# Router in nine steps, and half passes of keys and values in split rows, in a cross-attention and expert layer

**Trace summary.** How to read it: one execution, slowest core, us unless ns; L and a number is a source line. 1 busy time by engine, 2 the same in 40 slices (tenths; PEclk the granted TensorE clock), 3 DMA queues, 4 the chain that set the end, 5 groups by cost and what they waited for, 6 DMA issues and landing times.

```text
span 493.2 us, 10607 instructions
## 1 busy us (share of the span) xinstructions
PE 465.9 (94%) x3657; PEld 398.4 (81%) x3657; DVE 308.1 (62%) x890; ACT 229.9 (47%) x860; POOL 148.7 (30%) x163
## 2 busy tenths in 40 slices
PE   6999999999999999999998989988996999999995
PEld 6587887788888788878886877877885999999994
DVE  3788876667997777898677896957561223222221
ACT  2567655555646655656554554531441233233221
POOL 3576422226322236322234222241141011111101
PEclk9999999999999999999999999998997999999998
DMA  8934878675000000000001005038967999999960
GB/s 240 289 99 137 251 254 287 224 232 179 2 2 1 1 13 33 1 2 1 2 1 44 1 2 194 1 129 261 380 203 271 369 362 349 357 313 323 349 239 19
DMA packets 62469, 79.13 MB, mean 160 GB/s; under 512 B 6155, under 2 KB 54734, under 8 KB 62417
## 3 DMA queue, kind: packets, MB, share of 16 engines
q1 hardware_dynamic: 60592, 74.19, 46.3%
q0 software_dynamic: 1728, 4.23, 2.3%
q10 hardware_dynamic: 96, 0.04, 0.0%
HBM read 55.99 MB, written 22.99 MB: 160 GB/s over the span
## 4 chain that ended last, share of the span: by engine, by line
PE 78%; DVE 11%; issue 3%; DMA 3%; POOL 2%; ACT 2%; SPq 0%; DVEq 0%; POOLq 0%
PE ps_acc L839 10%; PE ps_a L764 8%; PE ps_acc L982 8%; PE ps_c L992 6%; PE ps_s L982 6%; PE ps_d L750 6%; PE ps_b L774 6%; PE ps_b L992 6%; PE ps_s L817 5%; PE ps_c L871 4%; PE ps_b L858 3%; PE ps_c L858 2%; DMA rows_list<-stage,pos_i 2%; PE ps_s L810 2%; PE ps_b L728 1%
## 5 line engine op out<-in xcount | busy, mean ns | idle before, releaser
L655 POOL TENSOR_TENSOR probs<-probs,recip 128x512 f32<-128x512 f32 x64 | 67.3, 1052 | 186.9 <-DVE recip L1715 186.8
L1172 ACT ACTIVATE probs<-ps_s,nmax 128x128 f32<-128x128 f32 x256 | 90.3, 365 | 62.3 <-DVE nmax L1701 62.3
L839 PE MATMUL ps_acc<-wout_split,oT 128*128 128x256 f32 x384 | 54.3, 291 | 6.3 <-DVE oT L1735 6.3
L839 PEld LDWEIGHTS ps_acc<-wout_split,oT 128*128 128x128 f32 x384 | 47.7, 190 | 10.8 <-DVE oT L1735 7.9
L685 POOL DMA_INDIRECT out_dram<-y_sb,xs_sb x20 | 19.8, 990 | 117.2 <-DVE y_sb L1775 116.3
L1692 DVE TENSOR_REDUCE rowmax<-ps_s 128x4 f32<-128x512 f32 x64 | 43.9, 686 | 16.5 <-PE ps_s L817 14.5
L764 PE MATMUL ps_a<-x_split,wq_split 128*128 128x512 f32 x192 | 52.1, 406 | 0.4 <-DVE x_split L1327 0.4
L1172 ACT ACTIVATION_READ_ACCUMULATOR probs<-ps_s,nmax 128x1 f32 x256 | 52.3, 204 | 0.0
L1260 ACT ACTIVATE hT<-ps_acc,b_cur 128x128 f32<-128x128 f32 x80 | 22.7, 369 | 60.8 <-PE ps_acc L982 56.1
L982 PE MATMUL ps_acc<-xsT,w_sb 128*128 128x128 f32 x320 | 42.2, 296 | 2.0 <-DVE xsT L1672 2.0
L982 PEld LDWEIGHTS ps_acc<-xsT,w_sb 128*128 128x128 f32 x320 | 41.6, 211 | 3.0 <-DVE att_cur L1559 1.6
(11 more groups left out here) (247 smaller groups left out, 787.6 us busy)
## 6 DMA issues: line engine op xcount, KB each, us to landing
w_sb<-in_L_ffn_W_dram SPq DMA_DIRECT2D x40, 1024.0 KB, 8.0
rows_list<-filling SPq DMA_DIRECT2D x8, 2210.0 KB, 9.7
xs_sb<-rows_list SPq DMA_DIRECT2D x21, 130.0 KB, 4.3
b_sb<-in_L_ffn_b_dram SPq DMA_DIRECT2D x20, 128.0 KB, 9.0
x_sb<-in_x_dram SPq DMA_DIRECT2D x4, 512.0 KB, 6.7
ctx_sb<-in_ctx_dram SPq DMA_DIRECT2D x4, 384.0 KB, 4.0
wq_raw<-in_L_xattn_Wq_dram SPq DMA_DIRECT2D x2, 512.0 KB, 6.9
wout_raw<-in_L_xattn_Wout_dram SPq DMA_DIRECT2D x1, 1024.0 KB, 11.1
```

The costliest lines, as they stand in the source:

```text
L655: pool.tensor_tensor(part, part, over(recip[:, half, :], 2, P), ALU.mult).then_inc(probs_ready, 1)
L839: ins = pe.matmul(ps_acc[:, b * D:(b + 1) * D], oT[:, o, b * P:(b + 1) * P], wout_split[:, w, hp, :], start=(hp == 0 and b % 2 == 0 and i ...
L1172: ins = act.activation(probs[n % 2][:, half * GT + b, :], ps_s[:, half * GP + b * P:half * GP + (b + 1) * P], ACT.Exp, bias=nmax[:, half, ...
```

**Timings so far.**

- median of 3 runs: 496.62 us (495.91 to 497.52)
- profiled execution, its own time: 494.95 us
- its span: 493.2 us
- busy: TensorE / VectorE / ScalarE / POOL: 465.9 / 308.1 / 229.9 / 148.7 us
- mean granted TensorE clock: 0.987
- 160 to 200 us (attention): TensorE / VectorE busy: 40.00 / 29.03 of 40 us
- 260 to 300 us (last group): TensorE / VectorE busy: 35.90 / 33.10 of 40 us
- 330 to 340 us: TensorE busy, clock: 7.76 of 10 us, 0.85
- 370 to 380 us: TensorE busy, clock: 5.20 of 10 us, 0.72
- 400 to 440 us (expert tiles): TensorE / VectorE busy: 40.00 / 10.85 of 40 us

**Task.**

```
x1  = layer_norm(x) (twice, the second with g_norm)
q   = x1 @ Wq;   k, v = split(ctx @ Wkv)          # 256 -> 1024, 192 -> 1024 each
att = softmax(q k^T, null key first) v @ Wout     # then layer_norm * g_out
x2  = x + tanh(g_xattn) * att
h   = layer_norm(x2)
e   = argmax(softmax(h @ Wr));  p = max(softmax(h @ Wr))
out = x2 + tanh(g_ffn) * p * (gelu(h @ W1[e] + b1[e]) @ W2[e] + b2[e])
```

**Change tried.** It has three parts. First, the low part of the last 64 context features moves to a slot of its own (`ctx_split` 3), and the weights hold high and low in the two halves of the rows of slot 2. A projection has four passes of 128 rows and one of 64 rows. The 64-row pass of keys uses rows 0 to 63 and comes last; that of values uses rows 64 to 127 and comes first, and in units 2 to 27 the two are issued one right after the other. Second, the router's parts 0 to 7 become nine functions, some of them in halves, and are called from other places of VectorE's order, a new one at the end of a unit among them. Third, the late router (last group) and the first expert tiles are put into another order on TensorE, VectorE, ScalarE and POOL, and the second half of the turned `h2` is copied by VectorE.

```diff
-            wv_split = on(attention, "wv_split", [P, 4, INNER], F32R)
+            wv_split = on(attention, "wv_split", [P, 3, INNER], F32R)   # wk_split too
-            ctx_split = on(attention, "ctx_split", [P, 2, 3, GP], F32R)
+            ctx_split = on(attention, "ctx_split", [P, 2, 4, GP], F32R)
+        K_LOW_ROWS, V_LOW_ROWS = slice(CB, P), slice(0, CB)
...
-            KV_PASSES = ((0, 0), (0, 1), (1, 0), (2, 2), (3, 2))
+            KV_PASSES = ((0, 0), (0, 1), (1, 0), (2, 2))
+            def last_of_k(n):
+                g, hp = divmod(n, HP)
+                pe.matmul(ps_d[:, :], wk_split[0:CB, 2, hp * P:(hp + 1) * P], ctx_split[0:CB, g % 2, 3, :],
+                          start=False, stop=True, skip_group_check=True).then_inc(proj_k, 1)
+            def first_of_v(unit):
+                g, half, b = unit
+                pe.matmul(v_bank(unit), ctx_split[CB:P, g % 2, 3, b * P:(b + 1) * P],
+                          wv_split[CB:P, 2, half * GP:(half + 1) * GP], start=True, stop=False, skip_group_check=True)
+            def with_keys(n):
+                return v_units(n)[0] if 1 < n < UNITS - 1 and v_units(n) else None
+            def begin_v(n):
+                unit = with_keys(n)
+                if unit is not None:
...
+                    pe.wait_ge(pT_ready, 2 * n - 1)
+                last_of_k(n + 1)
+                if unit is not None:
+                    first_of_v(unit)
...
                     project_q(n + 1)
                     project_k(n + 1)
+                    begin_v(n)
...
             outputs(0, 1)
             hidden(0, 2)
             turn_next(0, 2)
-            outputs(0, 2, 0, FC // 2)
             pe.wait_ge(h2_ready, NG)
             turn_h2(ps_a, 0).then_inc(side_ps, 1)
             turn_h2(ps_d, 1).then_inc(h2_turned, 1)
-            outputs(0, 2, FC // 2, FC)
+            outputs(0, 2, 0, 2)
...
             router_logits().then_inc(tall_ps, 1)
-            hidden(0, 3, 0, 2)
+            outputs(0, 2, 2, FC // 2)
             turn_tall(ps_a, talls_before(UNITS) + 1).then_inc(side_ps, 1)
-            hidden(0, 3, 2, FC)
-            turn_next(0, 3)
+            outputs(0, 2, FC // 2, FC)
+            hidden(0, 3, 0, 1)
...
             router_counts().then_inc(side_ps, 1)
-            outputs(0, 3)
+            hidden(0, 3, 1, FC)
+            outputs(0, 3, 0, FC // 2)
+            turn_next(0, 3)
+            outputs(0, 3, FC // 2, FC)
...
             def after_maxima(n):
+                if g > 0 and hp == 1:
+                    take_attention(g - 1)
...
             def after_first_denominator(n):
                 if g == NG - 1:
+                    if hp == 1:
+                        attention_moments()
                     if hp == 2:
-                        router(g - 1, 1)
+                        times_gain()
                     if hp == 3:
-                        router(g - 1, 2)
+                        add_x(g - 1, GT // 2, GT)
+                        sum_moments(0, GT // 2)
                     if hp == 4:
-                        router(g - 1, 4)
+                        norm_sum(g - 1)
+                    if hp == 5:
+                        label_rows(g - 1)
                     if hp == 6:
-                        router(g - 1, 6)
-                    if hp == 7:
-                        router(g - 1, 7)
+                        choose_expert()
...
+            def after_side(n):
+                if g == NG - 1:
+                    if hp == 0:
+                        first_tile()
+                    if hp == 1:
+                        attention_variances()
+                    if hp == 2:
+                        add_x(g - 1, 0, GT // 2)
+                    if hp == 3:
+                        sum_moments(GT // 2, GT)
+                        sum_variances()
+                    if hp == 4:
                         take_b1(0, 0)
...
                 denominator(n, 1)
                 null_probs(n)
                 if n == UNITS - 1:
-                    early_experts()
+                    coefficients(NG - 2)
+                    positions()
+                    early_counts()
                 if n >= 1:
                     oT_low(n - 1)
+                if n == UNITS - 1:
+                    early_experts()
...
+            last = NG - 1
             take_b1(0, 1)
+            take_b1(0, 2)
+            taken_early()
+            take_attention(last)
             norm_next(0, 0)
-            take_attention(NG - 1)
             take_next(0, 0)
+            attention_moments()
+            attention_variances()
+            times_gain()
             norm_next(0, 1)
-            router(NG - 1, 0)
             finish(0, 0)
...
+            choose_expert()
+            coefficients(last)
+            take_counts(LATE_TASKS + 2)
+            positions()
+            late_experts()
+            finish(0, 2)
             norm_next(0, 3)
-            finish(0, 2)
             take_next(0, 3)
-            take_counts(LATE_TASKS + 2)
-            router(NG - 1, 7)
-            late_experts()
```

More of the change, by code:

```diff
@@ L500, in weights, with rows @@
                 second_weights(e, i, j, reused)
-            def rows(i, j, reused=True):
+            def rows(i, j, reused=True, listed_rows=0):
                 r = sp.value_load(row_i[0:1, ds(i * NB + j, 1)], min_val=0, max_val=FILL)
@@ L506, in rows @@
                     sp.wait_ge(sent[j], 16 * i)
+                if listed_rows:
+                    sp.wait_ge(listed, listed_rows)
                 sp.dma_start(xs_sb[j], rows_list[ds(r, P), :]).then_inc(xs_in[j], 16)
@@ L529, in _ @@
             sp.wait_ge(tables_ready, 1)
-            e = expert_of(1, 1)
-            first_weights(e, 1, 1)
+            weights(1, 1)
             sp.wait_ge(tables_ready, 2)
-            sp.wait_ge(listed, 16 * B)
-            rows(1, 1)
-            second_weights(e, 1, 1)
+            rows(1, 1, listed_rows=16 * B)
             with sp.Fori(1, NU // NB - 1) as i:
@@ L621, in _, with low_parts @@
             make(pool.memset(keep_scan[:, :, 0:1], 0.0))
[L622 to L626, removed]
+            def low_parts(raw, split, rows, high, low):
+                cols = slice(HALF, INNER)
+                pool.wait_ge(high, 3)
+                pool.tensor_tensor(split[:, 1, cols], raw[:, 0, cols], split[:, 0, cols], ALU.subtract).then_inc(low, 1)
+                pool.wait_ge(high, 4)
+                pool.wait_ge(low, 3)
+                pool.tensor_tensor(split[rows, 2, cols], raw[rows, 1, cols], split[rows, 2, cols], ALU.subtract
+                                   ).then_inc(low, 1)
+                pool.wait_ge(low, 4)
             def norm_x(g):
@@ L695, in _ @@
             send(0, 1)
+            list_rows(NG - 1)
             send(0, 2)
-            list_rows(NG - 1)
             send(0, 3)
@@ L767, in project_q, with project_v @@
                 ins.then_inc(proj_q, 1)
-            def project_v(unit):
+            def with_keys(n):
[3 more added lines that the diff above has]
+                if unit is not None:
+                    if unit[1] == unit[2] == 0:
+                        pe.wait_ge(ctx_split_ready, 2 * (unit[0] + 1))
+                    pe.wait_ge(pT_ready, 2 * n - 1)
+                last_of_k(n + 1)
+                if unit is not None:
+                    first_of_v(unit)
+            def project_v(unit, begun=False):
                 g, half, b = unit
@@ L772, in project_v @@
                     pe.wait_ge(ctx_split_ready, 2 * (g + 1))
+                if not begun:
+                    first_of_v(unit)
                 for i, (w, c) in enumerate(KV_PASSES):
                     ins = pe.matmul(v_bank(unit), ctx_split[:, g % 2, c, b * P:(b + 1) * P],
-                                    wv_split[:, w, half * GP:(half + 1) * GP], start=(i == 0), stop=(i == 4))
+                                    wv_split[:, w, half * GP:(half + 1) * GP], start=False, stop=(i == 3),
+                                    skip_group_check=True)
                 ins.then_inc(proj_v, 1)
@@ L1014, in _ @@
             project_k(0)
+            last_of_k(0)
             keep_busy(x_columns, 1)
@@ L1052, in _ @@
                         null_scores(0, ps_d).then_inc(tall_ps, 1)
-                    project_v(unit)
+                    project_v(unit, begun=unit == with_keys(n))
                 if n == 1:
@@ L1252, in _, with tile @@
                     take_null(n // HP - 1)
-            def tile(i, j):
+            def tile(i, j, first=0, last=FC):
                 par, k = j % 2, i * 2 + j // 2
@@ L1256, in tile @@
                 act.wait_ge(y_ps[par], k)
-                for f in range(FC):
-                    if f % 4 == 0:
+                for f in range(first, last):
+                    if f % 4 == 0 or f == first:
                         act.wait_ge(h_ps[par], 2 * k + f // 4 + 1)
@@ L1299, in link, with moments, variances @@
                 dve.wait_ge(dve_chain, chained[0])
```

(156 more changed lines are left out.)

40 lines of the change are left out of this document (20 added, 20 removed).

**After the run.** Run time went down by 1.6%.

| | before | after |
|---|---|---|
| median of 4 runs | 496.26 us | 487.57 us (487.35 to 489.41) |
| ratio after / before | | 0.984 (95%: 0.981 to 0.987) |
| span of the profiled execution | 493.2 us | 486.0 us |
| TensorE busy | 465.9 us | 466.8 us |

What follows compares the result with a forecast made beforehand. The prediction took TensorE to bound the kernel, as long as VectorE keeps pace. Gains of 5.5 + 3 + 1.5 + 5.5 = 15.5 us, less 1.5 for returning waits, led to 482.6 us, between 477 and 489.

Steps and rivals of the forecast that it cites:

- Pairs of half passes: Attention units: 64-row key and value passes run side by side, saving 0.24 us in each of 26 units; counted as 5.5 us.
- Last group: Last group of attention: smaller router steps behind the output's low part give back half of TensorE's 6.3 us wait: 3 us.
- Last unit: Last attention unit: denominators and low part ahead of positions and tables, attention copy out of the first rows' way: 1.5 us.
- Expert tiles: Expert tiles: counts and positions come earlier, with more matrix work after them: 3.5 us of wait and 2 of clock.
- about 4 us: Late router before the expert tiles: counts and positions come about 4 us earlier.
- The clock: Hidden layer after the wait for normalised rows: 6.68 us against 3.84 undisturbed, at a lower granted clock; 2 us to gain.
- VectorE holding up every unit: Attention units: less VectorE slack turns the pairs' gain into 0.4 us waits in 26 units: 499 us; slower given 0.03.
- The 1.5 us taken off for waits that return elsewhere: Whole kernel: deduction of 1.5 us from the summed gain of 15.5 us, for waits that return elsewhere.

**Why the prediction held in direction and range, and missed in its largest step.**

The kernel became faster, by 8.7 us where 14 were forecast (496.26 to 487.57 us, ratio 0.984, 0.981 to 0.987). The main cause of the gain is the router's new order: in the last group of attention VectorE's steps no longer stand in front of the low part of the output that TensorE waits for (4.2 us of the 7.2 us between the profiled executions), and the late router comes earlier (1.9 us, and 1.2 us behind it where the clock dips less). With only the last group's calls put back the ratio to the kernel before was 0.992 (0.990 to 0.995) instead of 0.984, and the same units were 4.0 us longer. With only the late order put back it was 0.989 (0.985 to 0.993), which overlaps; that part rests on the traces. The largest gain of the forecast, from pairs of half passes, did not come at all. The time lies in the range by the range's width: it is 5.0 us above the forecast and 1.4 us below the upper end.

- **Pairs of half passes, 5.5 us forecast: nothing came.** The mechanism was seen rightly: two passes of 64 rows run side by side. The step that failed is the price, 0.23 us for a pair. It was read off the two 64-row passes that apply the mask, from their start to the next group's; but these are followed by more passes of 64 rows, and what the step from 128 rows to 64 costs lies ahead of their start (the four transposes just ahead of them take 0.54 us, the four before those 0.43). The key and value halves stand between passes of 128 rows and matmuls that fill 64 columns. There a pair takes 0.43 us, as much as the two full passes that it replaces (a unit's keys and values took 2.48 us before and 2.49 with the change), and a lone half 0.42. Issued twice or three times in a row the pair took 0.66 and 0.90 us: each further one costs the 0.23 us that was forecast, and about 0.2 us is paid once, half of it at the entry, where the load of the weights (0.18 us) starts only with the pair, and half at the exit. With the five full passes put back, the rest kept, the ratio was 0.981 (0.976 to 0.987), no slower, and the units with pairs were as long. The sum had no term for the six key and six value halves without a partner; the four units that hold most of them (0, 1, 28 and 29) took 1.3 us less with the full passes.
- **Last group, 3 us forecast: 4.2 us.** The step was right and undersized. I took half of the 6.3 us that TensorE waited for the low part of the output; 5.0 us of them went. The three waits in this group, 1.91, 1.32 and 0.57 us, went whole, the rest in other units.
- **Last unit, 1.5 us forecast for denominators and low part ahead of the positions, and for moving the copy of attention: 0.04 us.** The denominators do come earlier, and the wait for the low part fell from 1.47 to 0.69 us. But the positions, put behind them, are written 318.13 - 309.67 = 8.46 us after the unit's scores, where it was 320.80 - 313.70 = 7.10 us, and the first listed rows are normalised 0.6 us later. TensorE waits 1.90 us for them instead of 0.88. The copy of attention that left their way gave 0.6 us back. I had counted what moved ahead, not that the listed rows set the end of this stretch.
- **Expert tiles, 5.5 us forecast: 3.1 us.** The positions came 3.6 us earlier, counted from the hidden layer of tile (0, 1): 353.91 - 332.49 = 21.4 us instead of 25.0. This step held ("about 4 us"). The wait for rows ahead of tile (1, 1) fell by 2.8 us, from 4.45 to 1.65, where 3.5 were forecast, and a wait of 0.9 us for the weights of tile (0, 2), which had come just in time, took part of that back. The listed rows also took longer to land, 6.8 instead of 4.3 us. But that hardly costs: with the second weights of tile (1, 1) asked for behind the rows, the list landed about 1 us sooner and the ratio stayed at 0.983, as VectorE normalises those rows only once it has finished the tile before. The clock gave 1.2 us of the 2 forecast, and not surely by the order (below).
- **VectorE holding up every unit**, named as the strongest way to a slower kernel, did not occur: there was hardly a shorter unit for it to hold up, and units 2 to 25 took 224.2 us instead of 224.6. With the half passes in bf16 they took 222.1 us, and it hardly held them up there either. The 499 us given for this way were not worked out: 26 waits of 0.4 us on top of 496.6 us, less the 4.5 us of the last group and unit, would make 502.5.

The 1.5 us taken off for waits that return elsewhere did not decide the miss: the 5.5 us of the pairs alone are about as much as the whole of what is lacking. What remains open is the clock: the hidden layer of tile (1, 1) took 6.68 us before, 5.46 with the change, and 3.83 in two of its variants with nearly the same wait in front (granted clock 0.55, 0.69 and 1.00). So the 1.2 us of the last stretch can't be put down to the order with certainty.

**What to carry to other kernels.**

Half passes side by side pay only in a run of passes of the same rows: price a pair between its own neighbours, by the distances from the start of the group ahead to that of the group behind, and look whether weight loads run ahead on both sides. In an engine that works in order, put what another engine waits for ahead of bookkeeping, and cut bookkeeping into pieces; where a wait shrinks, find which of its releasers comes second, since that one sets the gain. A lone half pass that replaces a full one cost about twice as much here, so count those as well.

**What the runs showed of the hardware.**

- A run of 64-row pairs of 512 columns, between passes of 128 rows and matmuls that fill 64 columns, cost about 0.2 us beside 0.23 us for each pair: 0.43, 0.66 and 0.90 us for one, two and three. The extra lay on both sides: 0.34 us from the first pair to the second, 0.23 between further ones, 0.32 or 0.33 from the last to the next group. In bf16 a single pair took 0.33 us; its weight load took 0.09 us instead of 0.18.
- The number format did not change the speed at which a 64-row pass streams: a further pair in the 32-bit format (0.23 us) took what the mask's pair in bf16 takes (0.22 us).
- The granted clock after a wait is not settled by the wait's length. After somewhat over 2 us of waiting in all the same hidden layer took 5.46 us with the change (1.65 and 0.60 us of wait, granted clock 0.69, between the levels of 1.2 and 2.4 GHz) and 3.83 us with the full passes put back (1.91 and 0.60 us, granted clock 1.00, the higher level).
